# The reciprocal root of a layer norm: a guess by logarithm and exponential, and one third-order round

## The edit

The guess becomes exp(-0.5 ln(v + eps) + ln 0.375) on ScalarE, and one third-order round on VectorE follows, so a root takes five VectorE instructions and two of ScalarE. The first VectorE instruction runs beside ScalarE's. The table for both functions is loaded by hand at the start, in place of the warm-up instruction. In the interleaved places one step stands between two reductions where two stood before. GpSimd writes the two bias columns first.

```diff
@@ constants @@
-NEWTON = 3
+RSTD_FOLD = 0.375
@@ ScalarE: inside attention(), and in its program @@
-                weights_of(b - 1, range(3, 6))
+                weights_of(b - 1, range(3, 4))
+                if guess:
+                    guess_of(2, 1, slice(0, B // 2))
+                weights_of(b - 1, range(4, 6))
...
-            eng.wait_ge(cleared, 1)
-            eng.activation(warm[:, :], v_cur[0][:, 0, 0:1], ACT.Exp)
+            def guess_of(n, norm, bs):
+
+                eng.wait_ge(moments_ready, n + 1)
+                eng.activation(ln_log[:, bs], ln_mv[norm][:, bs, 1], ACT.Ln, bias=ln_bias[:, 0:1]).then_inc(log_ready, 1)
+                eng.wait_ge(log_ready, n + 1)
+                eng.activation(ln_guess[:, bs], ln_log[:, bs], ACT.Exp, bias=ln_bias[:, 1:2], scale=-0.5).then_inc(guess_ready, 1)
+
+            eng.preload_act_table_set("natural_log_exp_and_others")
+            eng.wait_ge(bias_ready, 2)
+            guess_of(0, 0, slice(0, EARLY))
             k_hi_of(0)
...
             for f in range(FILLS):
                 copy_queries(0, 0, f)
+            guess_of(1, 0, slice(EARLY, B))
             for n in range(EARLY, len(KEY_PARTS)):
                 k_hi_of(n)
...
-            attention(FINAL_B, 1, more=False)
+            attention(FINAL_B, 1, more=False, guess=True)
...
             eng.wait_ge(pv_done, KVH * B)
+            guess_of(3, 1, slice(B // 2, B))
             relu_half_of(0, 0)
@@ VectorE @@
-            def rstd_step(n, bs, step):
-
-                y, v, t, g = ln_rstd[n][:, bs], ln_var[:, bs], ln_t[:, bs], ln_i[:, bs]
+            def rstd_step(norm, bs, step):
+
+                v, z, t = ln_var[:, bs], ln_guess[:, bs], ln_t[:, bs]
                 if step == 0:
-                    return dve.tensor_scalar(v, ln_mv[n][:, bs, 1], EPS, None, ALU.add)
+                    return dve.tensor_scalar(v, ln_mv[norm][:, bs, 1], EPS, None, ALU.add)
                 if step == 1:
-                    return dve.tensor_scalar(g, v.bitcast(I32), 1, None, ALU.logical_shift_right)
+                    return dve.tensor_tensor(t, z, z, ALU.mult)
                 if step == 2:
-                    return dve.tensor_scalar(y.bitcast(I32), g, -1.0, float(0x5F3759DF), ALU.mult, ALU.add)
-                if step % 3 == 0:
-                    return dve.tensor_tensor(t, y, y, ALU.mult)
-                if step % 3 == 1:
-                    return dve.scalar_tensor_tensor(out=t, in0=t, scalar=-0.5, in1=v, op0=ALU.mult, op1=ALU.mult)
-                return dve.scalar_tensor_tensor(out=y, in0=t, scalar=1.5, in1=y, op0=ALU.add, op1=ALU.mult)
-
-            RSTD_STEPS = 3 + 3 * NEWTON
+                    return dve.scalar_tensor_tensor(out=t, in0=t, scalar=RSTD_FOLD ** -2, in1=v, op0=ALU.mult, op1=ALU.mult)
+                if step == 3:
+                    return dve.scalar_tensor_tensor(out=t, in0=t, scalar=-10.0 / 3.0, in1=t, op0=ALU.add, op1=ALU.mult)
+                return dve.scalar_tensor_tensor(out=ln_rstd[norm][:, bs], in0=t, scalar=5.0, in1=z, op0=ALU.add, op1=ALU.mult)
+
+            RSTD_STEPS = 5
...
             def second_norm_steps(n):

                 if n == 0:
                     dve.wait_ge(ln2_stat_ready, B // 2)
                     aggregates(1, 0, B // 2)
-                else:
-                    some_steps(1, slice(0, B // 2), range(2 * (n - 1), min(2 * n, RSTD_STEPS)), ln2_ready)
+                elif 2 <= n < 2 + RSTD_STEPS:
+                    some_steps(1, slice(0, B // 2), 2, range(n - 2, n - 1), ln2_ready)

             def first_norm_steps(n):

                 if n == 0:
                     dve.wait_ge(ln1_stat_ready, 1)
                     aggregates(0, EARLY, B)
-                elif n < 7:
-                    some_steps(0, slice(EARLY, B), range(2 * (n - 1), 2 * n), ln1_ready)
+                elif 2 <= n < 2 + RSTD_STEPS:
+                    some_steps(0, slice(EARLY, B), 1, range(n - 2, n - 1), ln1_ready)
@@ GpSimd @@
+            pool.memset(ln_bias[:, 0:1], EPS).then_inc(bias_ready, 1)
+            pool.memset(ln_bias[:, 1:2], float(math.log(RSTD_FOLD))).then_inc(bias_ready, 1)
             for n in range(2):
                 pool.memset(v_cur[n][:, :, :], 0.0).then_inc(cleared, 1)
```

More of the change, by code:

```diff
@@ L10 @@
+import math
 from contextlib import ExitStack
@@ L82, in xattn_moe_kernel @@
         fold = sb("fold", [2 * EXPERTS, EXPERTS])
-        warm = sb("warm", [P, 1])
         x_all = sb("x_all", [P, B, E_DIM])
@@ L92, in xattn_moe_kernel @@
         ln_t = sb("ln_t", [P, B])
-        ln_i = sb("ln_i", [P, B], I32)
+        ln_log = sb("ln_log", [P, B])
+        ln_guess = sb("ln_guess", [P, B])
+        ln_bias = sb("ln_bias", [P, 2])
         k_hi = sb("k_hi", [P, B, KVH * P], F32R)
@@ L175, in xattn_moe_kernel @@
         ln1_stat_ready, ln1_ready = sem("ln1_stat_ready"), sem("ln1_ready")
+        bias_ready, moments_ready, log_ready, guess_ready = (sem("bias_ready"), sem("moments_ready"), sem("log_ready"),
+                                                             sem("guess_ready"))
         cleared, k_ones_ready = sem("cleared"), sem("k_ones_ready")
@@ L605, in q_hi_of, with attention @@
                 eng.activation(q_hi[:, first - DIRECT:end - DIRECT, :], xn[:, first:end, :], ACT.Copy).then_inc(q_hi_ready, 1)
-            def attention(i, step, late=True, more=True, splits=()):
+            def attention(i, step, late=True, more=True, splits=(), guess=False):
                 b, p = 2 * i + step, step % 2
@@ L788, in link, with rstd @@
                 dve.wait_ge(vec, steps[0])
-            def rstd_step(n, bs, step):
-                y, v, t, g = ln_rstd[n][:, bs], ln_var[:, bs], ln_t[:, bs], ln_i[:, bs]
+            def rstd_step(norm, bs, step):
+                v, z, t = ln_var[:, bs], ln_guess[:, bs], ln_t[:, bs]
                 if step == 0:
-                    return dve.tensor_scalar(v, ln_mv[n][:, bs, 1], EPS, None, ALU.add)
+                    return dve.tensor_scalar(v, ln_mv[norm][:, bs, 1], EPS, None, ALU.add)
                 if step == 1:
-                    return dve.tensor_scalar(g, v.bitcast(I32), 1, None, ALU.logical_shift_right)
+                    return dve.tensor_tensor(t, z, z, ALU.mult)
                 if step == 2:
-                    return dve.tensor_scalar(y.bitcast(I32), g, -1.0, float(0x5F3759DF), ALU.mult, ALU.add)
-                if step % 3 == 0:
-                    return dve.tensor_tensor(t, y, y, ALU.mult)
-                if step % 3 == 1:
-                    return dve.scalar_tensor_tensor(out=t, in0=t, scalar=-0.5, in1=v, op0=ALU.mult, op1=ALU.mult)
-                return dve.scalar_tensor_tensor(out=y, in0=t, scalar=1.5, in1=y, op0=ALU.add, op1=ALU.mult)
-            RSTD_STEPS = 3 + 3 * NEWTON
-            def rstd(n, bs, ready):
+                    return dve.scalar_tensor_tensor(out=t, in0=t, scalar=RSTD_FOLD ** -2, in1=v, op0=ALU.mult, op1=ALU.mult)
[3 more added lines that the diff above has]
+            RSTD_STEPS = 5
+            def rstd(norm, bs, guess, ready):
                 for step in range(RSTD_STEPS - 1):
-                    link(rstd_step(n, bs, step))
-                rstd_step(n, bs, RSTD_STEPS - 1).then_inc(ready, 1)
+                    if step == 1:
+                        dve.wait_ge(guess_ready, guess + 1)
+                    link(rstd_step(norm, bs, step))
+                rstd_step(norm, bs, RSTD_STEPS - 1).then_inc(ready, 1)
             def queries(b):
@@ L838, in _ @@
                 last = dve.bn_aggr(ln_mv[0][:, b, :], ln_stat[:, b, :])
-            link(last)
-            rstd(0, slice(0, EARLY), ln1_ready)
+            last.then_inc(moments_ready, 1)
+            dve.wait_ge(moments_ready, 1)
+            rstd(0, slice(0, EARLY), 0, ln1_ready)
             dve.wait_ge(ln1_ready, 1)
@@ L886, in statistics, with some_steps @@
                 dve.bn_stats(ln_stat[:, b, :], x1[:, b, :]).then_inc(ln2_stat_ready, 1)
-            def some_steps(norm, bs, which, ready):
+            def some_steps(norm, bs, guess, which, ready):
                 for step in which:
+                    if step == 0:
+                        dve.wait_ge(moments_ready, guess + 1)
+                    elif step == 1:
+                        dve.wait_ge(guess_ready, guess + 1)
                     dve.wait_ge(vec, steps[0])
@@ L901, in aggregates @@
                     last = dve.bn_aggr(ln_mv[norm][:, b, :], ln_stat[:, b, :])
-                last.then_inc(vec, 1)
-                steps[0] += 1
+                last.then_inc(moments_ready, 1)
             def second_norm_steps(n):
@@ L973, in normalise @@
                     last = dve.bn_aggr(ln_mv[1][:, b, :], ln_stat[:, b, :])
-                link(last)
-                rstd(1, slice(first, end), ln2_ready)
+                last.then_inc(moments_ready, 1)
+                dve.wait_ge(moments_ready, 4)
+                rstd(1, slice(first, end), 3, ln2_ready)
                 tokens(first, end, groups)
```

## What the kernel has to compute

```python
def _layernorm(x, axis=-1, eps=1e-05):
    m = jnp.mean(x, axis=axis, keepdims=True)
    v = jnp.var(x, axis=axis, keepdims=True)
    return (x - m) / jnp.sqrt(v + eps)

...
        scores = jnp.einsum('bkgsd,bktd->bkgst', qh, kh) / scale
        weights = jax.nn.softmax(scores, axis=-1)
        out = jnp.einsum('bkgst,bktd->bkgsd', weights, vh)
...
            s = jax.nn.sigmoid(xf @ Wr.T + br)
            sg = s.reshape(T, G, E // G)
            group_w = jax.lax.top_k(sg, 2)[0].sum(-1)
            top_g = jax.lax.top_k(group_w, KG)[1]
...
```

## Where the time went without the edit

| | |
|---|---|
| time, median of 3 runs | 310.44 us (310.42 to 310.83) |
| the profiled execution's own time | 310.7 us |
| its span in the trace | 308.9 us |
| busy: TensorE / VectorE / ScalarE / GpSimd | 90% / 61% / 61% / 44% |
| chain that ended last: TensorE / VectorE / ScalarE | 67% / 20% / 3% |
| TensorE busy in 122 to 305 us (experts) | 178.12 of 183.00 us |
| x, batches 2 to 7 (768 KB): issue to landing | 5.0 us |
| w_raw, first four loads (128 KB): issue to landing, the last issued at 9.62 us | 8.0 us |
| ScalarE's warm-up exponential, 128x1 | 0.20 us |

### Profiler output for the unedited kernel

The page is one execution under the profiler, slowest core; times in us unless marked ns, Lnnn a source line. Parts: engine busy times, 40 slices in busy tenths (PEclk is TensorE's granted clock), DMA queues, the critical chain, the costliest instruction groups (busy, mean ns, idle before and its releaser), DMA issues.

```text
span 308.9 us, 4499 instructions
## 1 busy us (share of the span) xinstructions
PE 278.7 (90%) x1296; PEld 202.6 (66%) x1296; DVE 187.7 (61%) x343; ACT 187.2 (61%) x291; POOL 136.5 (44%) x187
## 2 busy tenths in 40 slices
PE   0479989999978898999999999999999999999594
PEld 0335545555535576878888888888888888887464
DVE  4997877777975879066635344353443534539935
ACT  5346786777876454468767576665766757655131
POOL 3655577656225145145333334333343243419930
PEclk9999999999999999999999999999999999999799
DMA  5910000000003001645554444443445434740103
GB/s 173 250 34 1 0 4 0 2 0 0 0 1 87 17 0 34 182 132 176 197 169 136 132 145 131 170 134 120 154 135 168 135 121 155 255 148 22 34 2 136
DMA packets 16430, 30.05 MB, mean 97 GB/s; under 512 B 2368, under 2 KB 11200, under 8 KB 16288
## 3 DMA queue, kind: packets, MB, share of 16 engines
q1 hardware_dynamic: 16272, 29.69, 30.5%
q10 hardware_dynamic: 144, 0.20, 0.2%
HBM read 28.70 MB, written 1.18 MB: 97 GB/s over the span
## 4 chain that ended last, share of the span: by engine, by line
PE 67%; DVE 20%; issue 4%; DMA 3%; ACT 3%; POOL 2%; POOLq 0%; DVEq 0%; SPq 0%; ACTq 0%
PE ps L488 26%; PE ps L458 24%; PE ps L334 5%; PE ps L365 4%; DVE shift L854 4%; PE ps L354 4%; DVE act_lo L1072 2%; DMA gate_bc<-gate_scratch 2%; DVE act L1068 1%; DVE ln_t L800 1%; PE ps L323 1%; DMA x_all<-x_in 1%; PE ps L343 1%; DVE ln_rstd L803 1%; DVE ln_t L802 1%
## 5 line engine op out<-in xcount | busy, mean ns | idle before, releaser
L1072 DVE TENSOR_TENSOR act_lo<-act,act_hi 128x1024 fp32r<-128x1024 f32 x31 | 41.2, 1329 | 75.7 <-ACT act_hi L661 74.7
L1166 POOL TENSOR_TENSOR w_lo<-w_raw,w_hi 128x256 fp32r<-128x256 f32 x32 | 36.5, 1139 | 62.0 <-ACT w_hi L631 62.0
L488 PE MATMUL ps<-act_hi,w_hi 128*128 128x512 f32 x136 | 54.2, 399 | 4.9 <-DVE act_lo L1072 4.6
L488 PE MATMUL ps<-act_lo,w_hi 128*128 128x512 f32 x136 | 53.9, 396 | 0.0
L488 PE MATMUL ps<-act_hi,w_lo 128*128 128x512 f32 x136 | 53.7, 395 | 0.0
L458 PE MATMUL ps<-xT_hi,w_hi 128*128 128x512 f32 x128 | 50.9, 397 | 0.0
L854 DVE TENSOR_REDUCE shift<-ps 128x4 f32<-128x512 f32 x64 | 43.0, 680 | 12.5 <-PE ps L334 12.1
L458 PE MATMUL ps<-xT_lo,w_hi 128*128 128x512 f32 x128 | 50.6, 396 | 0.0
L458 PE MATMUL ps<-xT_hi,w_lo 128*128 128x512 f32 x128 | 50.6, 396 | 0.0
L1171 POOL TENSOR_TENSOR w_lo<-w_raw,w_hi 128x256 fp32r<-128x256 f32 x34 | 30.4, 893 | 45.2 <-ACT w_hi L636 45.2
L1068 DVE TENSOR_TENSOR act<-probs,gate_bc 128x1024 f32<-128x1024 f32 x29 | 39.6, 1367 | 11.0 <-DMA gate_bc<-gate_scratch 8.2
(11 more groups left out here) (130 smaller groups left out, 374.7 us busy)
## 6 DMA issues: line engine op xcount, KB each, us to landing
gate_bc<-gate_scratch SPq DMA_DIRECT2D x30, 512.0 KB, 3.7
w_raw<-w_in SPq DMA_DIRECT2D x68, 128.0 KB, 2.1
v_all<-v_in SPq DMA_DIRECT2D x1, 1024.0 KB, 9.7
krep<-gate_scratch SPq DMA_DIRECT2D x2, 512.0 KB, 4.6
out<-x_all SPq DMA_DIRECT2D x4, 256.0 KB, 2.2
x_all<-x_in SPq DMA_DIRECT2D x1, 768.0 KB, 5.0
krep<-krep_in SPq DMA_DIRECT2D x4, 144.0 KB
x_all<-x_in SPq DMA_DIRECT2D x1, 256.0 KB, 3.2
```

Of the source, the lines that this page charges most:

```text
L488: last = pe.matmul(ps[:, 2 * c + h, :], w[p][:, c, :], a[p][:, toks], start=first and k == 0, stop=final and k == 2)
L1072: dve.tensor_tensor(act_lo[j % 2][:, :], act, act_hi[j % 2][:, :].bitcast(F32), ALU.subtract) \
L1166: pool.tensor_tensor(lo[:, :, :], w1_raw[j % 2][:, :, :], hi[:, :, :].bitcast(F32), ALU.subtract) \
```

## Forecast, written ahead of the run

The prediction took chains, not a busy engine, to bound the kernel where the change acts, TensorE from 122 us on. Gains 2.5 + 1.5 + 0.2 + 1.1 = 5.3, less 0.2 for collisions, gave 305.3 us, between 303.8 and 307.6.

## On the chip

The kernel now needs 1.4% less time.

| | before | after |
|---|---|---|
| time, median | 310.43 us (4 runs) | 306.48 us (4 runs, 306.0 to 306.69) |
| ratio to before, 95% interval | | 0.986 (0.9845 to 0.9875) |
| the profiled execution's own time / span | 310.7 / 308.9 us | 306.48 / 304.7 us |
| VectorE busy, instructions | 187.7 us, 343 | 181.2 us, 315 |
| ScalarE busy, instructions | 187.2 us, 291 | 188.7 us, 298 |

The kernel is 3.95 us faster.

The account below looks back on a forecast made before the run.

Parts of the forecast that it names:

- The start: Before the first score matmul: first root done near 6.4 us, 3.4 us earlier; matmul about 2.7 us earlier, counted as 2.5.
- the copies into the padded key tile: At the start: the k_pad copies on ScalarE and GpSimd begin to bind once the first score matmul comes 2.7 us earlier.
- the rest of x: At the start: x's remainder, 5.0 us to land, holds VectorE's statistics back, so 2.5 us is counted.
- Batch 0: Steps between batch 0's reductions: twelve put about 3.8 us on the chain; five of about 0.2 save some 2, counted 1.5.
- casts of weights: In batch 0: the down-cast of weights landing near 17 us holds ScalarE, so 1.5 us is counted instead of some 2.
- The last attention batch: In the last attention batch: fewer steps save about 0.6 us, ScalarE pays 0.4 for its two functions, leaving 0.2.
- The last root: Root before TensorE's transposes ends near 101 instead of 103.18 us; idle 1.31 us allows 1.2, less 0.1 for a later ReLU.
- The way to slower: Table loads: one each for logarithm and exponential, eight of 1.28 us, 10.2 against 5.1, giving 315.5 us; slower: chance 0.03.
- 0.2 for collisions: Whole kernel: 0.2 us taken off the summed gain of 5.3 us for new collisions.

## Afterwards

### Why the forecast was right in direction and too large at the start

The main cause of the gain of 3.95 us is the second root, that of batches 2 to 7. Before, its twelve small VectorE steps took turns with batch 0's reductions and put 3.75 us on the chain of waits (15.3 to 23.0 us); after, 0.52 us of one step is left there, and TensorE sets the pace. The two traces show 2.73 us gained in that stage, and with this one root put back the kernel took 308.97 us, 2.5 us more by the ratios. TensorE's matmuls become shorter within the stage, at a time of their own; ahead of that point the root gave 2.57 us and cost 2.59 when put back. The root of the last four batches' second norm gave another 1.2 us, the first one 0.8 us (0.27 us of it is hidden by a load of x that landed at 4.27 us in the profiled execution, against 4.00 before and 3.92 to 4.08 in six variants of the kernel).

**The start, forecast 2.5 us, measured 0.77 us: the step that failed.** The forecast took the old root from 5.07 to 9.76 us, set a root ending near 6.4 against it, and had the first score come 2.7 us earlier, cut to 2.5. Two things in that were wrong. The guess on ScalarE takes 0.29 us for the logarithm and 0.29 for the exponential, and VectorE goes on at 6.14, 0.80 us after its first step began, where the forecast had 0.57 (a guess at 5.64 us, four steps ahead of 6.4). Above all, 4.7 us was not the length of twelve steps: eight ran in 0.16 to 0.17 us each, four in 0.56, 0.57, 0.89 and 0.97 us, beside GpSimd's products that make the padded key tile. Those four hold 2.3 us of stretching (2.99 less 4 x 0.17). A shorter root doesn't take it away, for the products are still there: it fell on one root step (0.61 us), the normalisation (0.70 instead of 0.41) and two casts (1.08 and 1.13 instead of 0.29), together 2.4 us. With GpSimd's two large products for batch 0 left out, first statistics to first score took 7.29 us with the old root and 6.44 us with the new one; with them it took 8.82 and 8.09 us. These two cost 1.5 to 1.7 us with either root, and the root is worth 0.7 to 0.85 us. The forecast also had the copies into the padded key tile begin to set the first score; they ended at 10.08 us, 2.3 us ahead of it, and the row of that matmul names ScalarE's copy of the turned queries (qT), which comes after VectorE's casts. Nor did the rest of x hold anything back, as the forecast had it: with the products left out, its statistics began at 8.89 us without a wait.

The Trainium skill says in "SBUF — State Buffer", section "SBUF: two separate sides", that VectorE and GpSimd share a pair of ports as "an exclusive lock, not a bandwidth split", taken for a whole instruction by a VectorE operation in a two-port mode or, against a GpSimd operation that reads SBUF, one with two inputs in SBUF, or by the GpSimd operation, whichever starts first. The traces agree: the cast from 8.11 us ends at 9.19, just behind the first product's end near 9.04, and a step of 128x2, whose own work is 0.17 us, takes 0.97. By that rule the forecast would have counted the overlap with the products rather than the steps.

**Batch 0, forecast 1.5 us, measured 2.73 us: right mechanism, mis-sized.** The forecast had 3.8 us for the old steps, where the chain has 3.75, and five new ones of 0.2 us. That leaves 2.8 us, but it wrote some 2, a slip of its own sum, and took another 0.5 off since casts of weights landing near 17 us would hold ScalarE. They didn't: the last of them ended at 18.07 us, and ScalarE then stood idle for 0.63 us until TensorE had the next queries turned. That 2.8 lies so near 2.73 is in part luck: of the five steps only 0.52 us is left on the chain, 3.2 us less than before, but from 16.62 us on the chain runs through TensorE, and only 2.6 us of them came through.

**The last attention batch, forecast 0.2 us, measured 0.00.** The two traces are 3.23 us apart at the residual of batch 0, and again at the turning of the last batch's values. On the chains the old steps have 1.1 us in the last batch (82.2 to 86.1 us), the new root's two ScalarE functions 0.5 us (80.4 to 80.9 us); why none of the difference came through stays open, as this root was not put back alone.

**The last root, forecast 1.1 us, measured 1.19: the size by luck.** It ended at 98.76 us, 2.31 us after its start where the old one took 3.50 us, and not in the 1.3 us that were forecast; one step took 0.93 us beside GpSimd. The forecast had the root some 2.2 us shorter and let only 1.2 of it through, by TensorE's 1.31 us of idle time. In fact the root was 1.19 us shorter and all of it came through: the idle time went to 0.11 us, so that bound was not reached. With this root put back the 1.31 us returned, and that kernel took 307.25 us, 0.7 us more by the ratios.

**The way to slower** was a table each for logarithm and exponential. The trace has one table load, of 1.28 us, at the start, as before. The Trainium skill lists both functions in one set in "ScalarE: Activation LUTs", section "Table sets: the hidden batching unit", and the trace agrees.

The forecast, 305.3 us, was 1.2 us too low, inside its range of 303.8 to 307.6. Two terms missed by more than a microsecond, the start 1.7 us too large and batch 0 1.2 us too small; that they largely cancelled is luck. The four stages that it added up gained 4.7 us, against 5.1 with its 0.2 for collisions taken off. Of the 4.7, 0.27 us went to the later load of x and 0.12 us were lost from the last transposes on, and the medians differ by some 0.25 us less than the profiled pair.

### What to carry to other kernels

Before counting what a shorter chain of small instructions saves, take out of it what another engine's instruction put in: compare each step with its quickest copy of the same shape. Here that excess belonged to the neighbour and fell on the next instructions beside it, casts instead of root steps, so only the rest was saved. Small steps between paced instructions on the bounding engine are worth their whole length only until the next engine sets the pace; look which one it is and how far behind it stands.

### What the runs showed of the hardware

- Lengths of small instructions: VectorE's steps on 128x2, 128x4 and 128x6 mostly take 0.15 to 0.17 us where no GpSimd product runs beside them, ScalarE's logarithm and exponential 0.28 to 0.30 us. From the logarithm's start to VectorE's next step are 0.73 us (5.41 to 6.14), so a trip to ScalarE for two functions costs nearly as much as four VectorE steps, which start 0.20 us apart.
- A GpSimd product of 96x512 (1.04 us) stretched VectorE's instruction beside it to about its own length, a step on 128x2 (0.17 to 0.97) as well as a cast of 128x256 (0.29 to 1.13). VectorE's reductions of scores out of PSUM were not stretched: the one at 14.68 us before took 0.66 us beside such a product (14.40 to 15.44), no more than others.
- Among runs of nearly the same kernel TensorE's matmuls of 512 columns became shorter (0.63 to 0.39 us) at times some 3 us apart (24.3 and 27.6 us), while the granted clock reads 1.00 throughout these stretches. The run in which it came early was 0.75 us quicker through the attention. What sets the time was not tried.
